# DPP attention stage: VectorE's step reordered, own-key products and value weighing moved to GpSimd

## The chip, the cores and the metric

One Trainium2 chip, one of its cores. Its engines are TensorE (PE; PEld is its loading of weights), VectorE (DVE), ScalarE (ACT), GpSimd (POOL) and SyncE (SP), which here only issues transfers. The metric is the device time of one execution in microseconds, the median of several runs.

## What is computed

A network of six residual layers over x of 32 images with 16 x 16 tokens and 192 features. The change lies in the third, an attention in which each token chooses among subsets of its best keys. Per image and head (12 heads of 16 features), cut to what matters:

```python
sim = where(arange(T) <= i, k @ q_i, -inf)
_, top_idx = top_k(sim, 8)
for comb in COMBS:              # 8 single slots, 28 pairs of slots
    K, V = k[idx], v[idx]       # own token first, then the chosen slots
    gram = einsum('cnd,cmd->cnm', K, K)
    score = log(det(gram) + 1e-6) / (s + 1)
    w = softmax(einsum('cnd,d->cn', K, q_i) / 4)
    out_s = einsum('cn,cnd->cd', w, V)
y = softmax(scores) @ outs      # v[i] where there is no valid subset
return y @ W_proj.T + b_proj
```

The Gram matrix needs the products of the own key with 8 chosen keys ("own-key products", 8 a head) and of the chosen keys with each other (28 a head).

## The kernel before

The whole of x stays in SBUF (`x_res`); the layers are phases that run one after the other. `dpp_attention_phase` takes the 32 images in turn. An image has 256 tokens, two tiles of 128 (t = 0, 1), and six steps i = 0 to 5: step i treats four heads of tile t = i // 3. For the first tile 128 keys are in question, for the second 256. A loop holds two images per turn.

Every engine has a `body(n, u, i, back, last)` that lists its work of step i; `back(lag)` names the step that lies `lag` steps back. There is no scheduler: each engine runs its list in the order written, and semaphores tie the lists together. The work of a step's four heads passes through these stages:

- TensorE `scores` (for the next step), VectorE `find` (the 8 best and their indices, into `idxm`), TensorE `turn_indices` (transpose into the PSUM tile `m_ps`), ScalarE's copy to `idxT`, and SyncE's two transfers, which spread the indices over all partitions (`spread`);
- one step later VectorE `compare` (`onehot`, one comparison for each 128 keys) and TensorE `gather`: for each of four heads 24 (t = 0) or 48 (t = 1) matmuls select keys, values and norms;
- two steps later ScalarE copies each head into `keys` and `values`, and VectorE `products` multiplies keys with each other and with the own key into `prod` and sums 36 x 16 products a head into `dots`;
- once per tile, three steps after its last: VectorE `det_stage` (ends with two operations that wait for ScalarE's squares), ScalarE's exponentials and logarithm; then `log_stage` (lag 4), `weigh_stage` (lag 5, which ends with `pv`, the values times their weights `alpha`), and `add_out` (lag 6).

So steps 2 and 5 hold `det_stage` and `add_out`, 0 and 3 `log_stage`, 1 and 4 `weigh_stage`. TensorE's part: `turn_output` (36 float32 transposes that also sum `pv`, lag 5, steps 1 and 4), ScalarE's copy to `yT`, `project` (lag 6, steps 2 and 5, into `m_ps`). The projections of the next image (`front`, eight units) stand at `UNITS = {1: (0, 1, 2), 2: (3, 4, 5), 3: (6, 7)}`.

VectorE's order in a step is find, stage, products with their sum, add_out, own_facts (step 4), compare. GpSimd makes the squares (step 4) and the low parts of the features (steps 0 and 1), each behind a comparison of VectorE.

## Time and profile before

| | us |
|---|---|
| median of 3 runs | 7386.73 (7384.81 to 7387.98) |
| profiled execution | 7385.3 |
| its span in the trace | 7383.7 |
| busy: PE / DVE / ACT / POOL | 5374.1 / 4801.8 / 2267.5 / 1465.3 |

The profile is of one execution. Busy time is the time in which at least one instruction of the engine runs; waits stand as idle time in front of an instruction, with the one that released it behind "<-". A timeline gives the start of an instruction, its duration and a count; successive instructions of an engine overlap by some 0.1 us, so a cost on a full engine is read from start to next start. The mean clock of TensorE in the whole span was 0.739 of full speed. The steps below are of one image in the middle of the phase, from 3002.15 to 3107.55 us.

### The profile page before, as it was taken

The page shows a single profiled execution, that of the slowest core. Times are in us where ns is not written, and L with a number is a line of the kernel's source. Part 1 is how long each engine was busy: PE and PEld are TensorE (multiplying, and loading weights), DVE is VectorE, ACT ScalarE, POOL GpSimd, SP SyncE. Part 2 cuts the span into 40 slices and gives each one's busy share as a digit, 9 for nine tenths or more (in the row PEclk, how much of TensorE's full clock was granted, in tenths as well). Part 3 has the DMA queues.
Part 4 walks back from the last instruction along what each step waited for, and adds up shares of the span by engine and source line. Part 5 has one row for each costly group of instructions (what it writes and reads, how often), then busy time and mean ns, then how long its engine had stood idle before and what let it go on. Part 6 is the DMA issues. An engine that isn't in the chain of part 4 may idle for free. (4 is left out here: it accounts for less than half of the span.)

```text
span 7383.7 us, 140420 instructions
## 1 busy us (share of the span) xinstructions
PE 5374.1 (73%) x47540; PEld 4011.0 (54%) x47541; DVE 4801.8 (65%) x10669; ACT 2267.5 (31%) x5906; POOL 1465.3 (20%) x1237
## 2 busy tenths in 40 slices
PE   6777768787787778777877787743594498439990
PEld 2333337655565556555655565533483376439990
DVE  5777762369999999899999989972364333312223
ACT  3443332233333333333333333322220133223330
POOL 2233321100000000000000000003425200264446
PEclk8777779966666666667666766665797799569995
DMA  3000000011111111111111111111222100211113
GB/s 130 7 7 7 5 6 0 7 59 59 63 61 65 59 59 65 59 59 65 59 65 59 59 65 59 65 54 37 73 76 73 35 0 15 66 61 47 45 44 104
DMA packets 139788, 369.63 MB, mean 50 GB/s; under 512 B 29250, under 2 KB 94539, under 8 KB 113588
## 3 DMA queue, kind: packets, MB, share of 16 engines
q1 hardware_dynamic: 105428, 283.72, 11.2%
q0 software_dynamic: 33792, 78.69, 3.4%
q8 instruction: 314, 5.14, 0.3%
q14 instruction: 254, 2.08, 0.1%
HBM read 286.83 MB, written 75.50 MB: 49 GB/s over the span
## 5 line engine op out<-in xcount | busy, mean ns | idle before, releaser
L2619 PE MATMUL l2a_g<-l2a_feat,l2a_onehot 128*128 128x33 bf16 x27648 | 789.0, 185 | 614.7 <-DVE l2a_onehot L2498 483.9
L2619 PEld LDWEIGHTS l2a_g<-l2a_feat,l2a_onehot 128*128 128x128 bf16 x27648 | 765.1, 101 | 698.0 <-issue 645.5
L2566 PE MATMUL l2a_s<-l2a_qkT 32*128 32x128 f32 (+1 forms) x1536 | 576.7, 464 | 0.0
L2490 DVE TENSOR_REDUCE l2a_dots<-l2a_prod 128x144 f32<-128x2304 f32 x192 | 490.2, 2553 | 6.7
L1898 PE MATMUL l_y<-l_hc,l_selT 128*96 128x512 f32 x384 | 300.4, 877 | 263.1 <-POOL l_hc L1736 262.6
L2231 ACT COPY l2a_keys<-l2a_g 128x128 f32<-128x128 f32 x768 | 204.7, 266 | 859.0 <-PE l2a_g L2619 838.3
L2481 DVE TENSOR_TENSOR l2a_prod<-l2a_keys 128x1536 f32<-128x1536 f32 x192 | 337.6, 1758 | 172.7 <-ACT l2a_values L2233 144.1
L2542 PE MATMUL l2a_a<-l2a_tT,l2a_wqk 96*96 96x256 f32 x1024 | 403.5, 579 | 21.5 <-ACT l2a_tT L2159 21.5
L1736 POOL TENSOR_TENSOR l_hc<-l_hs,l_bc 128x512 f32<-128x512 f32 x192 | 243.6, 1269 | 713.5 <-DVE l_hs L1803 712.3
L2591 PE MATMUL l2a_m<-main_ident,l2a_pv 128*96 128x128 f32 x2304 | 343.6, 322 | 51.5 <-DVEq L2435 51.5
L2591 PEld LDWEIGHTS l2a_m<-main_ident,l2a_pv 128*96 128x96 f32 x2304 | 336.9, 204 | 58.0 <-issue 53.8
L2271 POOL TENSOR_TENSOR l2a_rest_f<-l2a_feat 128x384 f32<-128x384 f32 x32 | 31.3, 979 | 1684.2 <-ACT l2a_feat L2172 1684.2
L2498 DVE TENSOR_SCALAR l2a_onehot<-l2a_spread,l2a_pos 128x4096 bf16<-128x4096 bf16 x288 | 359.8, 1277 | 0.2 <-DMA l2a_spread<-l2a_idx_rows 0.2
L2542 PEld LDWEIGHTS l2a_a<-l2a_tT,l2a_wqk 96*96 96x96 f32 x1024 | 257.7, 259 | 163.6 <-ACT l2a_tT L2159 35.2
L695 PE MATMUL l3f_expert_h<-l3f_tT,l3f_w_own 96*128 96x256 f32 x2592 | 333.6, 287 | 8.6 <-POOL l3f_w_own L652 6.7
L2566 PEld LDWEIGHTS l2a_s<-l2a_qkT 32*128 32x128 f32 x1536 | 293.9, 237 | 68.2 <-issue 0.6
L695 PEld LDWEIGHTS l3f_expert_h<-l3f_tT,l3f_w_own 96*128 96x128 f32 x2592 | 320.3, 191 | 9.2 <-issue 7.1
L759 DVE TENSOR_TENSOR l3f_tT<-l3f_expert_tp,l3f_tT 96x512 fp32r<-96x512 f32 x72 | 49.5, 687 | 421.5 <-ACT l3f_tT L726 421.5
L652 POOL TENSOR_TENSOR l3f_w_own<-l3f_w,l3f_w_own 96x1536 fp32r<-96x1536 f32 x72 | 252.8, 3512 | 325.5 <-DVE l3f_w_own L753 325.5
L735 ACT ACTIVATE l3f_hT<-l3f_expert_h,l3f_b 128x256 f32<-128x256 f32 x432 | 181.4, 471 | 379.4 <-PE l3f_expert_h L695 379.4
L710 PE MATMUL l3f_expert_y<-l3f_w,l3f_hT 128*128 x1728 | 292.6, 326 | 0.0
L1803 DVE TENSOR_TENSOR_SCAN l_hs<-l_dA,l_state,l_dBu 128x512 f32<-128x512 f32 x192 | 261.5, 1362 | 37.1 <-ACT l_dA L1686 28.7
(412 smaller groups left out, 11663.4 us busy)
## 6 DMA issues: line engine op xcount, KB each, us to landing
l2a_spread<-l2a_idx_rows SPq DMA_DIRECT2D x192, 1024.0 KB, 4.7
rows_in<-main_zeros SPq DMA_DIRECT2D x1, 13824.0 KB, 59.5
l2f_xg<-rows_in SPq DMA_DIRECT2D x72, 192.0 KB, 2.4
rows_out<-l2f_ys POOLq DMA_DIRECT2D x72, 192.0 KB, 2.4
l3f_xg<-rows_in SPq DMA_DIRECT2D x72, 192.0 KB, 2.4
rows_out<-l3f_ys POOLq DMA_DIRECT2D x72, 192.0 KB, 2.4
l3f_w<-in_l3f_w SPq DMA_DIRECT2D x2, 4608.0 KB, 33.1
l_xT<-in_l_xT SPq DMA_DIRECT2D x16, 384.0 KB, 3.9
```

Source lines behind the costliest of these rows:

```text
L652: nc.gpsimd.tensor_tensor(w1_own[:, u, 1, :, :], w1[:, :, bass.ds(e, 1), :].rearrange("p h a f -> p h (a f)"), w1_own[:, u, 0, :, :].bitca ...
L695: ins = nc.tensor.matmul(h_ps[b][:, c % 2, :], w1_own[:, u, wp, h, c * P:(c + 1) * P], tT[:, u, tp_, h, :], start=h == 0 and wp == tp_, st ...
L710: ins = nc.tensor.matmul(y_ps[u][:, t * C:(t + 1) * C], hT[:, u, c, t * P:(t + 1) * P], w2[:, c, bass.ds(e, 1), :].rearrange("p a c -> p ( ...
L1803: nc.vector.tensor_tensor_scan(hs[:, g % 2, :], dA[:, g % 2, :], dBu[:, g % 2, :], state[:, 0, g:g + 1], ALU.mult, ALU.add).then_inc(scan_ ...
L1898: nc.tensor.matmul(y_ps[:, :], selT[:, g, :], hc[:, g % 2, :], start=g == 0, stop=g == G - 1).then_inc(hc_used, 1)
L2481: nc.vector.tensor_tensor(every[:, :, SLOTS * HS:4 * SLOTS * HS].rearrange("p j (d x) -> p j d x", d=3), rows.unsqueeze(2).broadcast_to([P ...
L2490: nc.vector.tensor_reduce(dots[:, quad_of(s[2]), 0:NPROD], prod[:, :, :, :], AX.X, ALU.add).then_inc(S["dots_ready"], 1)
L2498: ins = nc.vector.tensor_scalar(onehot[:, kt, :], spread[:, :], pos[:, kt:kt + 1], None, ALU.is_equal)
L2542: ins = nc.tensor.matmul(o[0:HC, j * T:(j + 1) * T], wqk[:, h, 2 * (k - 1) + j, :], tT[:, h, :], start=h == 0, stop=h == 1)
L2566: nc.tensor.matmul(o, qkT[rows, u, j, t * P:(t + 1) * P], qkT[rows, u, 4 + j, 0:nk], start=True, stop=False, skip_group_check=True)
L2591: ins = nc.tensor.matmul(m_ps[0:HC, h * P:(h + 1) * P], pv[:, a, h * HC:(h + 1) * HC], consts["ident"], start=a == 0, stop=a == SLOTS)
L2619: ins = nc.tensor.matmul(o[:, a * FEAT:a * FEAT + 2 * HS + 1], onehot[:, kt, at:at + P], feat3[:, s[1], kt, part, h, 0:2 * HS + 1], start= ...
```

## The change

VectorE's step becomes find, stage, own_facts (step 4), compare, products, add_out, `det_end` (the last two operations of `det_stage`), sums. The own-key products go to GpSimd (`cross_products`, into a tile of their own with two buffers), and the sum is made in two instructions, of `prod` and of `cross_prod`. `keys` has two buffers. The weighing of the values goes from `weigh_stage` to GpSimd (`weigh_values`, three instructions, a step later), so `turn_output` moves from steps 1 and 4 to 2 and 5, and `project` into the middle of `gather` of the same step. GpSimd waits at each step for the products of VectorE's step before. ScalarE loads a table set with both logarithm and exponential once per two images in place of twice per tile, takes the logarithm at the head of its next step, and makes the `yT` copy ahead of its other tile work. The diff, cut:

```diff
-        keys = m.sb("keys", [P, QUAD, EXT, HS])
+        keys = m.sb("keys", [P, 2, QUAD, EXT, HS])
-        prod = m.sb("prod", [P, QUAD, NPROD, HS])
+        prod = m.sb("prod", [P, QUAD, NPROD - SLOTS, HS])
+        cross_prod = m.sb("cross_prod", [P, 2, QUAD, SLOTS, HS])
...
@@ ScalarE @@
+                def keep_tables():
+                    nc.scalar.add_instruction(mybir.InstLoadActFuncSet(name=nc.get_next_instruction_name(),
+                                                                       engine=mybir.EngineType.Activation,
+                                                                       act_func_set_id=LN_AND_EXP))
...
+                    if i == 0 and u == 1:
+                        keep_tables()
+                    if stage(back, LOGS):
+                        log_det(*stage(back, LOGS))
...
-                        act.wait_ge(S["dots_ready"], counted(q))
+                        if not (isinstance(q, int) and q < 2):
+                            act.wait_ge(S["dots_ready"], counted(q - 1))
...
+                    if stage(back, OUT):
+                        turned(*stage(back, OUT))
                     if stage(back, DET):
                         bend(*stage(back, DET))
                         logs(*stage(back, DET))
...
-                    if stage(back, WEIGH):
-                        turned(*stage(back, WEIGH))
@@ GpSimd @@
+                def weigh_values(n, u, t):
+                    r = n * 2 + t
+                    pool.wait_ge(S["alpha_ready"], counted(r + 1))
+                    pool.wait_ge(S["yT_psum"], counted(r))
+                    for h in range(0, H, 4):
+                        ins = nc.gpsimd.tensor_tensor(
+                            pv[:, 0:SLOTS, h * HS:(h + 4) * HS].rearrange("p a (h d) -> p h a d", h=4),
+                            values[:, t, h:h + 4, :, 0:HS],
+                            alpha[:, h:h + 4, :].unsqueeze(3).broadcast_to([P, 4, SLOTS, HS]), ALU.mult)
+                    ins.then_inc(S["pv_ready"], 1)
+
+                def cross_products(s):
+                    q, t = count_of(s), s[2] // QUADS
+                    pool.wait_ge(S["kv_ready"], counted(q * QUAD + QUAD))
...
+                    nc.gpsimd.tensor_tensor(cross_prod[:, s[2] % 2, :, :, :], keys[:, s[2] % 2, :, 0:SLOTS, :],
+                                            mine.unsqueeze(2).broadcast_to([P, QUAD, SLOTS, HS]), ALU.mult
+                                            ).then_inc(S["cross_ready"], 1)
...
-                    s = back(2)
-                    if s and ((nxt and i == 4) or (i < 2 and in_range(n))):
-                        pool.wait_ge(S["onehot_ready"], counted(count_of(s) + 1))
+                    if back(3):
+                        pool.wait_ge(S["prod_ready"], count_of(back(3)) + 1)
                         hold(pool, S["pool_held"])
+                    if stage(back, OUT):
+                        weigh_values(*stage(back, OUT))
...
+                    if back(2):
+                        cross_products(back(2))
@@ VectorE @@
+                def sums(s):
+                    q = count_of(s)
                     dve.wait_ge(S["prod_ready"], q + 1)
-                    nc.vector.tensor_reduce(dots[:, quad_of(s[2]), 0:NPROD], prod[:, :, :, :], AX.X, ALU.add
-                                            ).then_inc(S["dots_ready"], 1)
+                    nc.vector.tensor_reduce(dots[:, quad_of(s[2]), SLOTS:NPROD], prod[:, :, :, :], AX.X, ALU.add)
+                    dve.wait_ge(S["cross_ready"], counted(q + 1))
+                    nc.vector.tensor_reduce(dots[:, quad_of(s[2]), 0:SLOTS], cross_prod[:, s[2] % 2, :, :, :], AX.X,
+                                            ALU.add).then_inc(S["dots_ready"], 1)
...
-                    if back(2):
-                        products(back(2))
-                    if stage(back, OUT):
-                        add_out(*stage(back, OUT))
                     nxt = next_image(n, u, last)
                     if nxt and i == 4:
                         own_facts(*nxt)
                     if back(1):
                         compare(back(1))
+                    if back(2):
+                        products(back(2))
+                    if stage(back, OUT):
+                        add_out(*stage(back, OUT))
+                    if stage(back, DET):
+                        det_end(*stage(back, DET))
+                    if back(2):
+                        sums(back(2))
@@ TensorE @@
-                    if i % QUADS == 2 and not zero(n):
-                        pe.wait_ge(S["yT_ready"], counted(n * 2 + (i // QUADS) - 1))
...
                     for j in range(QUAD):
+                        if j == 2:
+                            between()
...
                     if stage(back, OUT):
-                        project(*stage(back, OUT), held)
+                        turn_output(*stage(back, OUT), held)
                     if nxt:
                         for k in UNITS.get(i, ()):
                             front(*nxt, k)
-                    if stage(back, WEIGH):
-                        turn_output(*stage(back, WEIGH), held)
+
+                    def between():
+                        if stage(back, OUT):
+                            project(*stage(back, OUT), held)
```

VectorE in step 2, before. `l2a_det` is the last operation of the determinant stage, `l2a_prod` the products, `main_x_res` is `add_out`, `l2a_onehot` the comparison:

```order
L2378 TENSOR_TENSOR l2a_det<-l2a_both,l2a_feat 128x12x32
L43 REGISTER_ALU
L2475 REGISTER_ALU
L2481 TENSOR_TENSOR l2a_prod<-l2a_keys 128x4x384
L2483 TENSOR_TENSOR l2a_prod<-l2a_keys 128x4x64
L2486 TENSOR_TENSOR l2a_prod<-l2a_keys,l2a_feat 128x4x128
L2490 TENSOR_REDUCE l2a_dots<-l2a_prod 128x4x36
L2441 ISA
L2441 TENSOR_TENSOR main_x_res<-l2a_m,main_x_res 128x192
L2495 ISA
L2498 TENSOR_SCALAR l2a_onehot<-l2a_spread,l2a_pos 128x4096
```

The same place after (`l2a_both` and `l2a_det` are `det_end`); behind it follow only the sum of `cross_prod` and the next step's `find`:

```order
L2551 TENSOR_SCALAR l2a_onehot<-l2a_spread,l2a_pos 128x4096
L2526 REGISTER_ALU
L2533 TENSOR_TENSOR l2a_prod<-l2a_keys 128x4x384
L2535 TENSOR_TENSOR l2a_prod<-l2a_keys 128x4x64
L2492 ISA
L2492 TENSOR_TENSOR main_x_res<-l2a_m,main_x_res 128x192
L2429 REGISTER_ALU
L2430 TENSOR_TENSOR l2a_both<-l2a_both,l2a_bent 128x384
L43 ISA
L2431 TENSOR_TENSOR l2a_det<-l2a_both,l2a_feat 128x12x32
L43 REGISTER_ALU
L2541 TENSOR_REDUCE l2a_dots<-l2a_prod 128x4x28
```

The comparison moved from the end of the step to ahead of the products; `add_out` and the end of the determinant stage stand between products and sums.

TensorE in step 2 before, behind the scores: `l2a_wp` and `l2a_bp` are `project`, `l2a_a` the front units, `l2a_g` the gather.

```order
L2568 MATMUL l2a_s<-l2a_mask_bf,l2a_ident_bf 128x128
L2601 MATMUL l2a_m<-l2a_wp,l2a_yT 128x192 x2
L2602 MATMUL l2a_m<-l2a_bp,l2a_ones_row 128x192
L2533 REGISTER_ALU
L2542 MATMUL l2a_a<-l2a_tT,l2a_wqk 96x256 x4
L2533 REGISTER_ALU
L2542 MATMUL l2a_a<-l2a_tT,l2a_wqk 96x256 x4
L2533 REGISTER_ALU
L2550 MATMUL l2a_a<-l2a_wtok,l2a_tT 128x384 x2
L2552 MATMUL l2a_a<-l2a_btok,l2a_ones_row 128x384
L2612 ISA
```

And after; `l2a_m<-main_ident,l2a_pv` is `turn_output`:

```order
L2646 MATMUL l2a_m<-main_ident,l2a_pv 96x128 x18
L2590 REGISTER_ALU
L2599 MATMUL l2a_a<-l2a_tT,l2a_wqk 96x256 x4
L2590 REGISTER_ALU
L2599 MATMUL l2a_a<-l2a_tT,l2a_wqk 96x256 x4
L2590 REGISTER_ALU
L2607 MATMUL l2a_a<-l2a_wtok,l2a_tT 128x384 x2
L2609 MATMUL l2a_a<-l2a_btok,l2a_ones_row 128x384
L2669 ISA
L2676 MATMUL l2a_g<-l2a_feat,l2a_onehot 128x33 x48
L2656 MATMUL l2a_m<-l2a_wp,l2a_yT 128x192 x2
L2657 MATMUL l2a_m<-l2a_bp,l2a_ones_row 128x192
```

`project` moved from behind the scores to the middle of the gather, and the output transposes stand ahead of the front units.

## Rows read from the trace of the kernel before

**Rows 1.** The page's part 1: busy us, share of the span, instructions of each engine.
```profile
PE 5374.1 (73%) x47540; PEld 4011.0 (54%) x47541; DVE 4801.8 (65%) x10669; ACT 2267.5 (31%) x5906; POOL 1465.3 (20%) x1237
```

**Rows 2.** Stretches of one image, steps 2, 3, 4, 5, 0, 1: busy us, clock, DMA.
```profile
3002.15:3019.73 17.58, 17.58 (x167) 13.38 (x166) 16.23 (x44) 7.43 (x22) 0.00 (x0) 0.79 0.16 62
3019.73:3033.57 13.84, 13.84 (x136) 9.08 (x134) 12.88 (x27) 7.45 (x23) 0.00 (x0) 0.87 0.22 78
3033.57:3055.01 21.44, 19.38 (x153) 13.03 (x151) 20.63 (x44) 3.82 (x18) 2.38 (x3) 0.59 0.14 50
3055.01:3074.50 19.49, 8.84 (x211) 7.44 (x211) 18.48 (x44) 6.89 (x19) 0.00 (x0) 0.75 0.16 58
3074.50:3090.72 16.22, 9.69 (x205) 7.94 (x205) 13.01 (x27) 6.51 (x20) 1.74 (x1) 0.61 0.20 69
3090.72:3107.55 16.83, 13.44 (x216) 10.62 (x217) 15.84 (x38) 4.00 (x17) 1.75 (x1) 0.60 0.16 65
```

**Rows 3.** VectorE's timeline, step 2: start us, us, line, operation, [idle before <-releaser].
```profile
3004.61 0.25 DVE L2354 TENSOR_TENSOR l2a_cross_n<-l2a_dots,l2a_inv_own 128x96 f32<-128x96 f32 x1
...
3011.69 0.56 DVE L2377 TENSOR_TENSOR l2a_both<-l2a_both,l2a_bent 128x384 f32<-128x384 f32 x1 [0.57 <-ACT l2a_bent L2194]
...
3013.07 1.76 DVE L2481 TENSOR_TENSOR l2a_prod<-l2a_keys 128x1536 f32<-128x1536 f32 x1 [0.23 <-DVE l2a_det L2378]
...
3015.08 0.68 DVE L2486 TENSOR_TENSOR l2a_prod<-l2a_keys,l2a_feat 128x512 f32<-128x512 f32 x1
3015.80 2.55 DVE L2490 TENSOR_REDUCE l2a_dots<-l2a_prod 128x144 f32<-128x2304 f32 x1
...
3018.53 1.28 DVE L2498 TENSOR_SCALAR l2a_onehot<-l2a_spread,l2a_pos 128x4096 bf16<-128x4096 bf16 x1
```

**Rows 4.** VectorE's timeline in steps 3, 4, 5 and 0 (same columns).
```profile
3027.17 1.76 DVE L2481 TENSOR_TENSOR l2a_prod<-l2a_keys 128x1536 f32<-128x1536 f32 x1 [0.66 <-ACT l2a_values L2233]
...
3043.41 1.75 DVE L2429 TENSOR_TENSOR l2a_pv<-l2a_values,l2a_alpha 128x1536 f32<-128x1536 f32 x1
...
3058.53 0.25 DVE L2354 TENSOR_TENSOR l2a_cross_n<-l2a_dots,l2a_inv_own 128x96 f32<-128x96 f32 x1
...
3083.13 1.76 DVE L2481 TENSOR_TENSOR l2a_prod<-l2a_keys 128x1536 f32<-128x1536 f32 x1 [2.91 <-ACT l2a_values L2233]
```

**Rows 5.** TensorE's timeline, end of step 1's work, then step 2's.
```profile
3004.02 4.09 PE L2591 MATMUL l2a_m<-main_ident,l2a_pv 128*96 128x128 f32 x36
...
3010.61 0.69 PE L2566 MATMUL l2a_s<-l2a_qkT 32*128 32x256 f32 x2
...
3013.68 1.59 PE L2601 MATMUL l2a_m<-l2a_wp,l2a_yT 96*128 96x192 f32 x4
...
3016.13 5.77 PE L2542 MATMUL l2a_a<-l2a_tT,l2a_wqk 96*96 96x256 f32 x16
...
3023.97 2.58 PE L2619 MATMUL l2a_g<-l2a_feat,l2a_onehot 128*128 128x33 bf16 x96
```

**Rows 6.** TensorE's timeline in steps 4 and 5.
```profile
3046.66 6.29 PE L2591 MATMUL l2a_m<-main_ident,l2a_pv 128*96 128x128 f32 x36
...
3060.62 0.48 PE L2566 MATMUL l2a_s<-l2a_qkT 32*128 32x128 f32 x2
...
3062.83 0.87 PE L2601 MATMUL l2a_m<-l2a_wp,l2a_yT 96*128 96x192 f32 x4
```

**Rows 7.** GpSimd's timeline in step 4.
```profile
3039.00 0.83 POOL L2271 TENSOR_TENSOR l2a_rest_f<-l2a_feat 128x384 f32<-128x384 f32 x1 [51.43 <-ACT l2a_feat L2172]
```

**Rows 8.** VectorE's timeline in steps 4 and 1: one line, beside and without GpSimd.
```profile
3039.07 1.18 DVE L2416 TENSOR_TENSOR l2a_skew<-l2a_ex,l2a_z 128x384 f32<-128x384 f32 x1
...
3095.33 0.55 DVE L2416 TENSOR_TENSOR l2a_skew<-l2a_ex,l2a_z 128x384 f32<-128x384 f32 x1
```

**Rows 9.** Groups of GpSimd by line: xcount | busy us, mean ns | idle before.
```profile
L1736 POOL TENSOR_TENSOR l_hc<-l_hs,l_bc 128x512 f32<-128x512 f32 x192 | 243.6, 1269 | 713.5 <-DVE l_hs L1803 712.3 <-PE l_y L1898 1.2
```

**Rows 10.** TensorE's timeline, last 25 of the 192 matmuls of one gather.
```profile
3081.64 0.87 PE L2619 MATMUL l2a_g<-l2a_feat,l2a_onehot 128*128 128x33 bf16 x25 [2.14 <-issue]
```

More of the change, by code:

```diff
@@ L1965 @@
 NPROD = 36
+LN_AND_EXP = 6
 def wrapped(ap, shift, depth):
@@ L2230, in body @@
                             h = s[2] % QUADS + QUADS * j
-                            nc.scalar.copy(keys[:, j, 0:SLOTS, :], src[:, :, 0:HS])
-                            nc.scalar.copy(keys[:, j, SLOTS:EXT, :], src[:, 0:EXT - SLOTS, 0:HS])
+                            nc.scalar.copy(keys[:, s[2] % 2, j, 0:SLOTS, :], src[:, :, 0:HS])
+                            nc.scalar.copy(keys[:, s[2] % 2, j, SLOTS:EXT, :], src[:, 0:EXT - SLOTS, 0:HS])
                             ins = nc.scalar.copy(values[:, t, h, :, :], src[:, :, HS:2 * HS + 1])
@@ L2260, in _ @@
                 split_high(0, 0)
+                keep_tables()
                 steps(act, body)
@@ L2264, in _ @@
             def _(pool):
-                for name in ("rest_ready split_ready square_ready").split():
+                for name in ("rest_ready split_ready square_ready pv_ready cross_ready").split():
                     pool.sem_inc(S[name], 1)
+                def weigh_values(n, u, t):
[11 more added lines that the diff above has]
+                    pool.wait_ge(S["kv_ready"], counted(q * QUAD + QUAD))
+                    hold(pool, S["pool_held"])
+                    if not (isinstance(q, int) and q < 2):
+                        pool.wait_ge(S["dots_ready"], counted(q - 1))
+                        hold(pool, S["pool_held"])
+                    mine = feat[:, s[1], t, quad_of(s[2]), 0:HS]
+                    nc.gpsimd.tensor_tensor(cross_prod[:, s[2] % 2, :, :, :], keys[:, s[2] % 2, :, 0:SLOTS, :],
+                                            mine.unsqueeze(2).broadcast_to([P, QUAD, SLOTS, HS]), ALU.mult
+                                            ).then_inc(S["cross_ready"], 1)
                 def squares(n, u):
@@ L2307, in _ @@
                 for name in ("own_ready scored idx_found idxm_ready onehot_ready dots_ready bent_ready diff_ready "
-                             "det_ready denom_ready shifted pv_ready x_added").split():
+                             "det_ready denom_ready shifted alpha_ready x_added").split():
                     dve.sem_inc(S[name], 1)
@@ L2342, in det_stage @@
                     r = n * 2 + t
-                    chain, link, send, tt = chained("first_chain", 22, r)
+                    chain, link, send, tt = chained("first_chain", 20, r)
                     TT = nc.vector.tensor_tensor
@@ L2375, in det_stage, with det_end @@
                     dve.sem_inc(S["diff_ready"], 1)
+                    chain.close()
+                def det_end(n, u, t):
+                    r = n * 2 + t
+                    chain, link, send, tt = chained("end_chain", 2, r)
+                    TT = nc.vector.tensor_tensor
+                    mine = feat[:, u, t, :, 2 * HS]
                     dve.wait_ge(S["squared"], counted(r + 1))
@@ L2403, in weigh_stage @@
                     r = n * 2 + t
-                    chain, link, send, tt = chained("third_chain", 18, r)
+                    chain, link, send, tt = chained("third_chain", 17, r)
                     TT = nc.vector.tensor_tensor
@@ L2475, in products @@
                     dve.wait_ge(S["kv_ready"], counted(q * QUAD + QUAD))
-                    dims = [list(x) for x in keys[:, :, :, :].ap]
-                    rows = keys[:, :, 0:SLOTS, :].rearrange("p j a f -> p j (a f)")
+                    key = keys[:, s[2] % 2, :, :, :]
+                    dims = [list(x) for x in key.ap]
+                    rows = key[:, :, 0:SLOTS, :].rearrange("p j a f -> p j (a f)")
                     far_rows = bass.AP(tensor=rows.tensor, offset=rows.offset + HS,
@@ L2603, in project, with gather @@
                                      stop=True).then_inc(S["proj_ready"], 1)
-                def gather(s):
+                def gather(s, between):
                     q, t = count_of(s), s[2] // QUADS
@@ L2638, in body @@
                             front(*nxt, k)
-                    if stage(back, WEIGH):
-                        turn_output(*stage(back, WEIGH), held)
+                    def between():
+                        if stage(back, OUT):
+                            project(*stage(back, OUT), held)
                     if back(1):
-                        gather(back(1))
+                        gather(back(1), between)
+                    else:
+                        between()
                 for k in range(8):
```

21 lines of the change are left out of this document (9 added, 12 removed).

## Prediction

> **What bounds the kernel now.** I read first the busy shares [rows 1]: TensorE 73%, VectorE 65%. They average six phases. The change touches only the DPP phase, which is 32 images of six steps, so I read that phase alone, as the six steps of one image [rows 2], counted from where VectorE's `find` starts. Their lengths are 17.58, 13.84, 21.44, 19.49, 16.22 and 16.83 us for steps 2, 3, 4, 5, 0, 1: 105.4 us an image. VectorE is busy for 16.23 of 17.58, 12.88 of 13.84, 20.63 of 21.44 and so on, 97 of the 105.4 us. In steps 2 and 3 TensorE shows no idle time at all (17.58 of 17.58, 13.84 of 13.84), at a granted clock of 0.79 and 0.87 of full speed; in step 5 it works 8.84 of 19.49 us. So VectorE sets the pace, with TensorE close behind in steps 2 and 3 and slack in 5 and 0. VectorE's few idle stretches end with ScalarE's copies of the gathered keys (2.91 us in step 0, 0.66 in step 3 [rows 4]) or its squares (0.57 in step 2 [rows 3]).
>
> **Work that leaves VectorE.** The own-key products cost 0.72 us from start to next start, 3015.08 to 3015.80 [rows 3], in each of six steps. Weighing the values costs 1.75 us [rows 4] in steps 1 and 4. The sum of 2304 elements becomes one of 1792 and one of 512. From 1536 elements in 1.76 us and 512 in 0.68 us [rows 3] an element costs 1.05 ns and an instruction 0.14 us, so the split adds 0.14 us; where nothing stands between products and sums, the sum now waits some 0.1 us for them: 0.25 us back per step.
>
> **Waits that leave.** Products stand behind the comparison now, a whole step after the one that released their gather, so ScalarE's copies should be there: 2.91 and 0.66 us go, less the 0.2 us that a finished chain costs ahead of the next operation ([rows 3], 0.23). ScalarE's two table loads per tile go too; they are off the path, behind the copies, and I count them as nothing.
>
> **Steps 0, 1, 3, 4**, by those terms: step 0 16.22 - 2.91 - 0.72 + 0.25 + 0.2 = 13.1; step 1 16.83 - 0.72 - 1.75 + 0.25 = 14.6; step 3 13.84 - 0.66 - 0.72 + 0.25 + 0.2 = 12.9; step 4 21.44 - 0.72 - 1.75 + 0.25 = 19.2.
>
> **What GpSimd costs VectorE.** No row shows these forms on GpSimd; the nearest is 512 elements in 1.27 us [rows 9]. The three instructions that weigh values take 3.8 us; they start with VectorE's sums, 2.7 us before a step ends, and end about 1.2 us into the next, ahead of TensorE's need. The own-key products take 1.27 us and start once the gather's copies are there. In steps 1 and 4 that is inside VectorE's two-input work. There the trace shows a price: an operation of 0.55 us took 1.18 beside a GpSimd product of 0.83 us [rows 7, 8], so 0.63 us lost. Nothing lost is one end, the whole 1.27 us the other; I take 0.6 us, by that row, in steps 1 and 4: 15.2 and 19.8. In steps 2 and 5 it falls into a wait, in 0 and 3 beside searches. A rule speaks against taking so little: the Trainium skill, "SBUF — State Buffer", section "SBUF: two separate sides", says that the two engines share a pair of ports as an exclusive lock for a whole instruction, and that the loser fully blocks. By the row the loss was most of the 0.83 us, which agrees; by the rule each product could cost 1.27 us, and the sum would be 1.3 us an image (40 us in all) higher.
>
> Saved in the four steps: 3.1 + 1.6 + 0.9 + 1.6 = 7.2 us.
>
> **What the change puts on the path.** Before, the values' transposes (`turn_output`) ran in steps 1 and 4 and `project` a step later, first thing behind the scores; `add_out` found its result ready. Now both are in the step of `add_out`, and in TensorE's order stand: index transpose, scores, `turn_output`, in step 2 also front units 3 to 5 of the next image, half a gather, then `project`. VectorE waits for it in `add_out`, and behind that wait are queued `det_end`, both sums and the next `find`, on whose indices TensorE's next step begins. So the list can't overlap the next step.
>
> Step 2 on TensorE, by start to next start: it begins when the indices are there, 3004.61 - 3002.15 = 2.5 us into the step [rows 2, 3]. Index transpose 0.2 (an estimate between the gather's 2.58 / 96 = 0.03 and the units' 5.77 / 16 = 0.36 a matmul), scores 3013.68 - 3010.61 = 3.1, transposes 4.1, units 3 to 5 3023.97 - 3016.13 = 7.8, half of the gather's 2.58 = 1.3, `project` 3016.13 - 3013.68 = 2.5 [rows 5]: 19.0 us, so ready at 21.5. VectorE's tail behind it: reduction and `add_out` 3018.53 - 3015.80 = 2.73, the split 0.14, `det_end` 3013.07 - 3011.69 = 1.38 [rows 3], a handover 0.1: 4.35. Step 2 takes 25.8 us, 8.2 more than 17.58. VectorE itself would be at `add_out` after 9.0 (`find` and determinant stage, 3011.69 - 3002.15 - 0.57) + 1.2 (comparison, 3019.73 - 3018.53) + 2.0 (products, 3015.08 - 3013.07) + 0.1 = 12.3, so it stands 9.2 us.
>
> Step 5: no front units. `find` of a second tile takes 3058.53 - 3055.01 = 3.5 [rows 2, 4]. Scores 3062.83 - 3060.62 = 2.2 [rows 6], transposes 4.1 to 6.3 [rows 5, 6]: TensorE is through at 3.5 + 0.2 + 2.2 + 4.1 = 10.0 (12.2), the comparison (two of 1.2) only at 3.5 + 6.5 + 2.4 = 12.4. From there half a gather of 192 (as the 96 of [rows 5]) 2.6, and `project` 1.5 (0.87 us for its first part [rows 6]) to 2.5, say 1.9: ready at 17.0; plus 4.35 gives 21.3, 1.9 more than 19.49.
>
> **The sum.** 8.2 + 1.9 - 7.2 = 2.9 us more per image. In 30 images that is 87; the first has neither wait, the last no front units behind its transposes: some 9 and 7 us less. 87 - 16 = 71 on the profiled execution's 7385.3 us, which lies 1.4 us below the median: 7385.3 + 71, about 7455 us. The work that VectorE loses is real; it is bought with a serial piece of TensorE.
>
> **Rivals.**
> *TensorE's clock carries it.* Faster. Step 2 had a granted clock of 0.79 [rows 2], a mean between its two levels (1.0 is 2.4 GHz, 0.5 is 1.2), and the same transposes took 4.09 or 6.29 us [rows 5, 6]. Transposes ahead of the units might find or leave it at the upper level. At full clock the 19.0 us shrink to 19.0 x 0.79 = 15 to 15.5, step 2 to 22.4 (+4.8), step 5 to 21.0 (+1.5), and with no loss to GpSimd the saving is 8.4: 2.1 us less per image, 7385.3 - 63 - 16 = about 7305. It decides at a list of some 16 us. For it: step 3 stood at 0.87. Against: step 4, whose list held a front unit, scores and the transposes like the new step 2, stood at 0.59 [rows 2].
> *The list costs more.* Transposes at 6.29 in step 2 (+2.2), a gather stalled before `project` in step 5 as one was by 2.14 us at its end [rows 10] (+2.1), `project` slow (+0.6), products blocking fully (+1.3): 9.1 more per image, 7385.3 + 273 - 16 = about 7640.
> *No wait at all.* If `project` came before VectorE needs it, steps 2 and 5 would be 12.3 + 4.35 = 16.7 and 18.9: 7.2 + 0.9 + 0.6 = 8.7 less per image, 7385 - 278 = about 7107. It needs a list of 10 us where even full clock gives 15; only a misread order could bring it.
> *They cancel.* A list of about 16.5 us, or smaller savings: within 15 us (0.2%, about what a measurement of this kernel can tell from no change) of 7387.
>
> **How the numbers follow.** Forecast case, 7402 to 7520: 0.50. Dearer list, up to 7640: 0.13. Cancel: 0.10. Clock, 7300 to 7372: 0.20. No wait: 0.07. Slower 0.63, same 0.10, faster 0.27. The range 7300 to 7620 leaves out the last case and the end of the dearer one.
>
> **What would show it.** Right: VectorE idle ahead of `add_out` (released by TensorE's product into `m`), some 9 us in step 2 and 2 to 3 in step 5, 300 us or more in all; step 2 about 26 us, steps 0 and 3 about 13; no VectorE wait for ScalarE's values; the weighing on GpSimd ended before `turn_output`; some 0.6 us longer two-input operations beside GpSimd in steps 1 and 4; VectorE's busy time down by 32 x (6 x 0.68 + 2 x 1.75 - 0.84) = 216 us. Wrong: `add_out` without idle ahead of it, or step 2 under 23 us. If steps 0 and 3 stay at 16 and 14, the wait for copies has only changed its name.

## The result, and the profile after

The changed kernel takes 7464.36 us (median of 6 runs, 7458.06 to 7472.76), the kernel before 7384.81 us (6 runs, 7384.28 to 7387.98). The ratio is 1.0108, with a 95% interval of 1.0095 to 1.0121: slower by 80 us, where 7455 was forecast. The profiled execution has a span of 7462.0 us.

Part 1 of its page, to be laid beside [rows 1]:

```profile
PE 5487.6 (74%) x47540; PEld 4064.7 (54%) x47541; DVE 4701.5 (63%) x10605; ACT 2106.3 (28%) x5792; POOL 1899.9 (25%) x1621
```

VectorE works 100 us less, GpSimd 435 us more, and the time is longer, so VectorE now stands idle for longer. The stretches of one image say where: steps 2, 3, 4, 5, 0, 1 as in [rows 2] (start and end, length, busy us of PE, PEld, DVE, ACT, POOL, clock, DMA share, GB/s):

```profile
3029.87:3055.41 25.54, 21.55 (x222) 16.23 (x218) 16.50 (x44) 8.93 (x36) 2.28 (x2) 0.86 0.11 43
3055.41:3068.36 12.95, 9.29 (x23) 5.20 (x23) 12.33 (x26) 2.06 (x4) 1.19 (x1) 0.50 0.20 82
3068.36:3088.19 19.83, 18.50 (x263) 11.63 (x261) 19.02 (x43) 3.45 (x17) 5.70 (x7) 0.50 0.16 54
3088.19:3110.85 22.66, 18.02 (x295) 15.56 (x295) 18.84 (x44) 9.00 (x32) 4.08 (x3) 0.73 0.15 52
3110.85:3124.00 13.15, 8.23 (x157) 6.59 (x157) 12.49 (x27) 4.54 (x15) 2.92 (x2) 0.53 0.24 82
3124.00:3139.59 15.59, 12.58 (x80) 8.73 (x81) 14.42 (x37) 3.39 (x12) 3.72 (x4) 0.58 0.21 70
```

Step 2 takes 25.54 us (17.58 before) with VectorE busy for 16.50 of them, and step 5 22.66 (19.49). The other four are shorter: 12.95, 19.83, 13.15, 15.59, where 13.84, 21.44, 16.22 and 16.83 stood. One image can mislead, so here are the means over some 28 images of each whole trace, from the first MAX8 of a step to that of the next. Forecasts stand in the second row; they were built on the one image of [rows 2].

| step | 0 | 1 | 2 | 3 | 4 | 5 | sum |
|---|---|---|---|---|---|---|---|
| before, mean | 16.24 | 16.74 | 18.29 | 14.17 | 21.40 | 19.50 | 106.34 |
| forecast after | 13.1 | 15.2 | 25.8 | 12.9 | 19.8 | 21.3 | 108.1 |
| after, mean | 13.12 | 15.58 | 25.23 | 12.96 | 19.83 | 22.46 | 109.17 |

The sum grew by 2.8 us an image (forecast: 2.9). The wait itself, in VectorE's timeline of step 2, which answers to [rows 3] (L2403 is an operation to come back to; the last two rows are the comparison and the wait of step 5):

```profile
3032.91 0.55 DVE L2402 TENSOR_TENSOR l2a_bent<-l2a_dots,l2a_cross_n 128x384 f32<-128x384 f32 x1
3033.50 1.13 DVE L2403 TENSOR_TENSOR l2a_away<-l2a_values,l2a_cross 128x96 f32<-128x96 f32 x1
...
3042.84 0.42 DVE L2535 TENSOR_TENSOR l2a_prod<-l2a_keys 128x256 f32<-128x256 f32 x1
3051.31 0.36 DVE L2492 TENSOR_TENSOR main_x_res<-l2a_m,main_x_res 128x192 f32 x1 [8.05 <-PE l2a_m L2657]
...
3099.35 2.48 DVE L2551 TENSOR_SCALAR l2a_onehot<-l2a_spread,l2a_pos 128x4096 bf16<-128x4096 bf16 x2 [0.32 <-DVE l2a_ex L2419]
...
3105.97 0.36 DVE L2492 TENSOR_TENSOR main_x_res<-l2a_m,main_x_res 128x192 f32 x1 [2.13 <-PE l2a_m L2657]
```

The same line as a group, over the whole phase:

```profile
L2492 DVE TENSOR_TENSOR main_x_res<-l2a_m,main_x_res 128x192 f32 (+1 forms) x64 | 22.9, 358 | 320.3 <-PE l2a_m L2657 320.3
```

`add_out` waits 320.3 us for `project`, and no wait for ScalarE's copies of the gathered keys is left on VectorE. The list on TensorE that it waits for, from the arrival of the indices on (compare [rows 5]; the last two rows are step 5, compare [rows 6]):

```profile
3032.47 0.23 PE L2636 MATMUL l2a_m<-l2a_ident_bf,l2a_idxm 128*32 128x128 bf16 x1 [0.32 <-DVE l2a_idxm L2520]
...
3036.65 6.36 PE L2646 MATMUL l2a_m<-main_ident,l2a_pv 128*96 128x128 f32 x36
3042.84 3.62 PE L2599 MATMUL l2a_a<-l2a_tT,l2a_wqk 96*96 96x256 f32 x16
3046.30 1.45 PE L2607 MATMUL l2a_a<-l2a_wtok,l2a_tT 96*128 96x384 f32 x4
...
3048.52 1.37 PE L2676 MATMUL l2a_g<-l2a_feat,l2a_onehot 128*128 128x33 bf16 x48
3049.74 0.90 PE L2656 MATMUL l2a_m<-l2a_wp,l2a_yT 96*128 96x192 f32 x4
3050.57 0.59 PE L2657 MATMUL l2a_m<-l2a_bp,l2a_ones_row 1*128 1x192 f32 x2
...
3095.69 5.86 PE L2646 MATMUL l2a_m<-main_ident,l2a_pv 128*96 128x128 f32 x36
3101.97 2.59 PE L2676 MATMUL l2a_g<-l2a_feat,l2a_onehot 128*128 128x33 bf16 x96 [0.42 <-DVE l2a_onehot L2551]
```

`project` starts 19.9 us into the step and VectorE goes on at 21.4; forecast were 19.0 and 21.5. The granted clock behind it in three pieces of that list: index transpose with scores, transposes of the values, units 3 and 4, after:

```profile
3032.47:3036.65 4.18, 4.18 (x13) 1.90 (x14) 3.92 (x13) 0.53 (x3) 1.50 (x1) 0.73 0.01 2
3036.65:3042.84 6.19, 6.19 (x37) 6.19 (x38) 5.80 (x10) 0.00 (x0) 0.00 (x0) 0.63 0.04 16
3042.84:3046.30 3.46, 3.46 (x19) 2.64 (x17) 0.42 (x2) 2.81 (x6) 0.00 (x0) 1.00 0.66 277
```

and the transposes and the units (one piece each) before:

```profile
3004.02:3007.95 3.93, 3.93 (x38) 3.92 (x36) 3.52 (x16) 0.83 (x2) 0.00 (x0) 1.00 0.45 183
3016.13:3021.90 5.77, 5.77 (x18) 4.10 (x18) 5.77 (x12) 0.83 (x2) 0.00 (x0) 0.63 0.21 58
```

In this pair of images the transposes and units 3 and 4 have changed places between the levels: 6.19 and 3.46 us now, 3.93 and 5.77 before, 9.65 against 9.70 together. That is not so in every image. In the very next one of the same trace the transposes of step 2 ran at full clock:

```profile
3145.96 4.12 PE L2646 MATMUL l2a_m<-main_ident,l2a_pv 128*96 128x128 f32 x36
...
3156.82 0.90 PE L2656 MATMUL l2a_m<-l2a_wp,l2a_yT 96*128 96x192 f32 x4
```

That step took 22.89 us (3139.59 to 3162.48). Of the 28 images 4 are like it, with steps of 22.4 to 22.9 us; in the other 24 the transposes took 5.75 to 6.86 us. Units 3 to 5 take 5.68 us in all 28, so nothing is paid back in the four.

GpSimd's timeline, own-key product and weighing:

```profile
3033.02 1.50 POOL L2306 TENSOR_TENSOR l2a_cross_prod<-l2a_keys,l2a_feat 128x512 f32<-128x512 f32 x1 [2.36 <-ACT l2a_values L2251]
...
3085.87 3.10 POOL L2292 TENSOR_TENSOR l2a_pv<-l2a_values,l2a_alpha 128x512 f32<-128x512 f32 x3 [6.81 <-DVE l2a_prod L2535]
```

The product lies right over VectorE's L2403 above, which took 1.13 us instead of 0.32. I call the difference the **excess**: the duration of a VectorE instruction that overlaps a GpSimd one, less the median of the same line without overlap. In the after trace it is 0.85, 0.81, 1.73 and 1.11 us an image in steps 1, 2, 4 and 5, about nothing in 0 and 3, and 145.7 us in all (sums over the DPP phase); before it was 36.4 us, almost all in step 4.

One wait that I had not looked for stands on ScalarE, in the middle of the phase (2500 to 4800 us):

```profile
L2249 ACT COPY l2a_keys<-l2a_g 128x128 f32<-128x128 f32 x504 | 140.0, 278 | 452.0 <-PE l2a_g L2676 223.5 <-POOL l2a_pv L2292 220.0
```

### The profile page after: what moved, and what is told of

It is laid out like the page before. It is cut to its first block and busy times, and to the rows that moved or that the text cites. A ratio compares the mean times of both kernels' runs of the same rounds, so it can differ in the third digit from the quotient of the medians.

```text
span 7462.0 us, 141645 instructions
## 1 busy us (share of the span) xinstructions
PE 5487.6 (74%) x47540; PEld 4064.7 (54%) x47541; DVE 4701.5 (63%) x10605; ACT 2106.3 (28%) x5792; POOL 1899.9 (25%) x1621
## 5 line engine op out<-in xcount | busy, mean ns | idle before, releaser
L2676 PE MATMUL l2a_g<-l2a_feat,l2a_onehot 128*128 128x33 bf16 x27648 | 817.2, 185 | 374.2 <-ACT l2a_values L2251 184.7
L2623 PE MATMUL l2a_s<-l2a_qkT 32*128 32x128 f32 (+1 forms) x1536 | 717.0, 565 | 0.0
L2306 POOL TENSOR_TENSOR l2a_cross_prod<-l2a_keys,l2a_feat 128x512 f32<-128x512 f32 x192 | 250.2, 1303 | 1206.5 <-DVE l2a_dots L2543 651.7
L2646 PE MATMUL l2a_m<-main_ident,l2a_pv 128*96 128x128 f32 x2304 | 384.7, 347 | 26.3 <-POOL l2a_pv L2292 25.9
L2623 PEld LDWEIGHTS l2a_s<-l2a_qkT 32*128 32x128 f32 x1536 | 357.9, 288 | 83.0
L2541 DVE TENSOR_REDUCE l2a_dots<-l2a_prod 128x112 f32<-128x1792 f32 x192 | 387.8, 2020 | 14.0 <-DVE l2a_det L2431 9.4
L2646 PEld LDWEIGHTS l2a_m<-main_ident,l2a_pv 128*96 128x96 f32 x2304 | 375.5, 225 | 26.8 <-issue 26.8
L2599 PE MATMUL l2a_a<-l2a_tT,l2a_wqk 96*96 96x256 f32 x1024 | 314.5, 476 | 21.5 <-ACT l2a_tT L2169 21.5
L2292 POOL TENSOR_TENSOR l2a_pv<-l2a_values,l2a_alpha 128x512 f32<-128x512 f32 x192 | 197.5, 1056 | 496.6 <-DVE l2a_prod L2535 476.4
L440 POOL DMA_INDIRECT rows_in<-l3f_dispatch_xn,l3f_dispatch_at x128 | 122.9, 960 | 646.6 <-ACT l3f_dispatch_xn L416 607.9
```

The lines of the kernel that those rows point to most:

```text
L2306: nc.gpsimd.tensor_tensor(cross_prod[:, s[2] % 2, :, :, :], keys[:, s[2] % 2, :, 0:SLOTS, :], mine.unsqueeze(2).broadcast_to([P, QUAD, SLO ...
L2541: nc.vector.tensor_reduce(dots[:, quad_of(s[2]), SLOTS:NPROD], prod[:, :, :, :], AX.X, ALU.add)
L2599: ins = nc.tensor.matmul(o[0:HC, j * T:(j + 1) * T], wqk[:, h, 2 * (k - 1) + j, :], tT[:, h, :], start=h == 0, stop=h == 1)
L2623: nc.tensor.matmul(o, qkT[rows, u, j, t * P:(t + 1) * P], qkT[rows, u, 4 + j, 0:nk], start=True, stop=False, skip_group_check=True)
L2646: ins = nc.tensor.matmul(m_ps[0:HC, h * P:(h + 1) * P], pv[:, a, h * HC:(h + 1) * HC], consts["ident"], start=a == 0, stop=a == SLOTS)
L2676: ins = nc.tensor.matmul(o[:, a * FEAT:a * FEAT + 2 * HS + 1], onehot[:, kt, at:at + P], feat3[:, s[1], kt, part, h, 0:2 * HS + 1], start= ...
```

## The experiments

My theory: the change loses because `project` ends a serial list of TensorE and VectorE's `add_out` waits for it with the next step's `find` queued behind; without that wait the change would be a gain. Rivals: the time went to contention with GpSimd, or to TensorE's clock.

### Project directly behind the transposes

```diff
                         turn_output(*stage(back, OUT), held)
+                        project(*stage(back, OUT), held)
...
-                        gather(back(1), between)
+                        gather(back(1), lambda: None)
```

> The changed kernel with `project` directly behind `turn_output`, ahead of the front units and the gather; nothing else differs. Theory (the wait in add_out is the serial list of TensorE): the list to `project` shrinks from 21.2 us into step 2 to about 2.75 + 4.2 + 5.9 + 0.6 + 1.4 = 14.8, step 2 from 25.2 to about 19.1, step 5 from 22.5 to about 19.7: 8.9 us less per image, about 7200 us. Rival (TensorE's total work is the bound, the wait only shows where it is paid): the units and the gather come later by as much, and the time returns as waits for ScalarE's values or for scores in step 3 and 0; above 7380 us.

Measured: 7243.4 us, ratio 0.982 [0.9804, 0.9836]. On TensorE `project` now starts 13.6 us into this step 2 and VectorE's wait has shrunk (TensorE, then VectorE):

```profile
3042.83 6.18 PE L2646 MATMUL l2a_m<-main_ident,l2a_pv 128*96 128x128 f32 x36
3049.56 0.89 PE L2656 MATMUL l2a_m<-l2a_wp,l2a_yT 96*128 96x192 f32 x4 [0.55 <-ACT l2a_yT L2229]
...
3051.11 0.36 DVE L2492 TENSOR_TENSOR main_x_res<-l2a_m,main_x_res 128x192 f32 x1 [1.82 <-PE l2a_m L2657]
```

The mean step 2 is 18.56 us instead of 25.23, and the wait in `add_out` 53.0 us in all instead of 320.3. One place in TensorE's list is worth 221 us and turns a loss of 1.1% into a gain of 1.8%. It fell 43 us short of what I expected. That lies in step 5, whose mean is 21.39 us and not 19.7: there `det_end` now runs beside a GpSimd instruction in 24 of the 32 images (shown under "Both"), and the whole excess rose from 146 to 188 us.

### add_out last

```diff
-                    if stage(back, OUT):
-                        add_out(*stage(back, OUT))
                     if stage(back, DET):
                         det_end(*stage(back, DET))
                     if back(2):
                         sums(back(2))
+                    if stage(back, OUT):
+                        add_out(*stage(back, OUT))
```

> The changed kernel with add_out behind det_end and sums, as the last work of VectorE's step. Theory: the 3.9 us of det_end and sums fall into the wait of step 2 and some 2.5 of them into that of step 5, about 6.4 us less per image, about 7275 us; VectorE still idles some 4 to 5 us ahead of add_out in step 2. Rival (TensorE's total work is the bound): the wait grows by what was moved and the time stays at 7464 us.

Measured: 7301.5 us, 0.990 [0.9883, 0.9917]. With 3.8 us of VectorE's work (3051.59 to 3055.41 in the changed kernel's timeline) moved ahead of the wait, the wait fell to 103.9 us and the mean step 2 to 21.08. The time is 26 us above the 7275 expected; the excess in step 5 rose here too, by some 0.7 us an image. The result confirms the other half of the account: what counted was the work queued behind `add_out`.

### Both

The two edits above in one kernel.

> Both: project directly behind turn_output, and add_out last. Theory: project is ready 14.8 us into step 2 and add_out asks at about 17: no wait, steps 2 and 5 fall to VectorE's own 17.5 and 19.8, 10.4 us less per image than the changed kernel, about 7150 us, faster than both kernels. Rival (TensorE's total work): not under 7350 us.

Measured: 7207.8 us, 0.9768 [0.9752, 0.9785]. The wait in `add_out` is gone (12.4 us), yet the time is 58 us above what I expected. Step 5 has most of it, with a mean of 20.96 us where 19.8 was expected. VectorE first, then GpSimd:

```profile
3192.75 0.55 DVE L2430 TENSOR_TENSOR l2a_both<-l2a_both,l2a_bent 128x384 f32<-128x384 f32 x1
3193.34 2.12 DVE L2431 TENSOR_TENSOR l2a_det<-l2a_both,l2a_feat 128x384 f32<-128x384 f32 x1
...
3193.30 1.74 POOL L2322 TENSOR_TENSOR l2a_rest_f<-l2a_feat 128x816 f32<-128x816 f32 x1 [11.23 <-ACT l2a_feat L2188]
```

The last operation of `det_end` took 2.12 us instead of 0.56 beside a GpSimd instruction of 1.74; it is lengthened like this in 16 of the 32 images. GpSimd starts it when VectorE's products end; in the changed kernel VectorE then stood in `add_out` and nothing was lost. The wait had covered the contention. The whole excess is 191 us.

### The values weighed on VectorE again

`weigh_values` gone, its product back in `weigh_stage`, `turn_output` in steps 1 and 4, `project` ahead of the front units; the rest as in the changed kernel. A diff cut:

```diff
+                    link(TT(pv[:, 0:SLOTS, :].rearrange("p a (h d) -> p h a d", h=H), values[:, t, :, :, 0:HS],
+                            alpha[:, :, :].unsqueeze(3).broadcast_to([P, H, SLOTS, HS]), ALU.mult))
...
-                        weigh_values(*stage(back, OUT))
...
+                    if stage(back, WEIGH):
+                        turn_output(*stage(back, WEIGH), held)
```

> The changed kernel with the weighing of the values back on VectorE in weigh_stage, turn_output back in steps 1 and 4 and project first behind the scores; own-key products, order of VectorE and table loads stay changed. Theory: no wait in add_out, steps 2 and 5 at about 17 and 19, steps 1 and 4 longer by 1.75 us each: some 8 us less per image than the changed kernel, about 7225 us. Rival (TensorE's total work, or the order of comparison and products itself, makes the kernel slower): 7400 us or more.

Measured: 7333.5 us, 0.9934 [0.9917, 0.9951]. Faster than before, so the change without the moved weighing does pay, but by a third of what I expected. No wait of note is left (8.2 us in `add_out`). The excess is 228 us, the highest but one of all runs: with no waits to fall into, GpSimd's instructions met VectorE's two-input work in every step (0.36, 0.85, 0.93, 0.86, 1.83, 2.29 us in steps 0 to 5). In step 5 `det_end` was hit in 31 of the 32 images.

### Sums first

`project` early, and VectorE's order products, sums, `det_end`, `add_out`, to take `det_end` away from GpSimd's instruction.

```diff
                         products(back(2))
-                    if stage(back, OUT):
-                        add_out(*stage(back, OUT))
-                    if stage(back, DET):
-                        det_end(*stage(back, DET))
                     if back(2):
                         sums(back(2))
+                    if stage(back, DET):
+                        det_end(*stage(back, DET))
+                    if stage(back, OUT):
+                        add_out(*stage(back, OUT))
```

> The version with project directly behind turn_output, and VectorE's order compare, products, sums, det_end, add_out, so that what GpSimd starts behind the products runs beside the sums and not beside det_end. The version with add_out last ran at 7208 us, and in its step 5 an operation of det_end took 2.1 us instead of 0.56 beside GpSimd's 1.74 us. Theory: 1.5 us less in step 5, about 45 us in all: 7160 us. Rival (the logarithm behind the later det_end, or TensorE, takes it back): 7200 us or more.

Measured: 7241.8 us, 0.9809 [0.9792, 0.9825]: 34 us slower than "both", where I expected it faster. The excess of step 5 did fall (1.09 us an image instead of 1.73). But VectorE's timeline has a new gap, once per turn of the loop:

```profile
3213.35 0.36 DVE L2492 TENSOR_TENSOR main_x_res<-l2a_m,main_x_res 128x192 f32 x1 [0.27 <-DVE l2a_det L2431]
3216.80 0.89 DVE L2504 MAX8 l2a_top<-l2a_s 128x8 f32<-128x128 f32 x4 [3.09 <-issue]
```

Over the whole run, as a group:

```profile
L2504 DVE MAX8 l2a_top<-l2a_s 128x8 f32<-128x128 f32 (+1 forms) x768 | 220.6, 349 | 47.2 <-issue 41.2 <-PE l2a_s L2625 5.5 <-DVE l2a_det L2431 0.5
```

In "both" the same entry is 9.8 us. Per turn that is 0.7 us where the turn ends in sums of 2.0 and 0.7 us and `add_out`, and 2.9 where it ends in three short operations. The other runs agree: with a sum of 2.0 or 2.55 us among the last three operations of a turn the entry is 8.5 to 12.2 us in every one, and it is absent in the kernel before, whose turn ends in two comparisons of 1.28 us. My reading is that coming round the loop takes time which long work already issued hides; no run was made to test that. The own-key products also slipped in steps 0 and 3, with an excess of 0.54 and 0.52 us there (0.33 and 0.42 in "both").

### Own-key products on VectorE again

```diff
-                    if back(2):
-                        cross_products(back(2))
...
+                    nc.vector.tensor_tensor(prod[:, :, 0:SLOTS, :], key[:, :, 0:SLOTS, :],
+                                            mine.unsqueeze(2).broadcast_to([P, QUAD, SLOTS, HS]), ALU.mult
+                                            ).then_inc(S["prod_ready"], 1)
...
-                    nc.vector.tensor_reduce(dots[:, quad_of(s[2]), SLOTS:NPROD], prod[:, :, :, :], AX.X, ALU.add)
+                    nc.vector.tensor_reduce(dots[:, quad_of(s[2]), 0:NPROD], prod[:, :, :, :], AX.X, ALU.add
```

> The changed kernel with the own-key products back on VectorE, as the last of its products, and one sum of 36 products a head; GpSimd keeps the weighing of the values. Theory (a GpSimd product beside VectorE's two-input work costs VectorE most of its own length, 0.8 us as the trace of the changed kernel shows): steps 0 and 3 gain 0.5 us each, steps 1 and 4 lose the 0.85 us and gain 0.5, steps 2 and 5 are set by TensorE: nothing on balance, 7450 to 7475 us. Rival (the products on GpSimd are nearly free): 0.47 us more in four steps, 60 us, about 7520 us.

Measured: 7449.5 us, 1.0088 [1.0071, 1.0105], against 1.0108 for the changed kernel: 15 us less. The two intervals overlap, though all four runs (7421.0 to 7453.5) lie below the lowest of the changed kernel (7458.1). Taking this part of the change back costs nothing, while the excess fell to 48 us: its saving and its contention together are not what the change lost by. The wait in `add_out` is 266.2 us, but this trace is of the run of 7421.0 us, and in it the transposes of step 2 ran at full clock in 13 of 28 images, not 4. That is why its mean step 2 is 23.35 us; its wait and this step are not to be laid beside the changed kernel's.

### Own-key products twice

```diff
+                    nc.gpsimd.tensor_tensor(spare[:, :, :, :], keys[:, s[2] % 2, :, 0:SLOTS, :],
+                                            mine.unsqueeze(2).broadcast_to([P, QUAD, SLOTS, HS]), ALU.mult
+                                            ).then_inc(S["twice"], 1)
+                    pool.wait_ge(S["twice"], q + 1)
```

> The changed kernel in which GpSimd makes each own-key product twice, first into a spare tile: 1.2 us more of GpSimd per step, nothing else. Theory (VectorE stands for the whole of a GpSimd product that falls beside its two-input work): 1.2 us more in steps 1 and 4 each, nothing in 2 and 5, which wait for TensorE anyway: 7464 + 30 x 2.4 = about 7535 us. Rival (half of it, as three short instructions in a row showed): about 7500. Rival (no contention): 7464.

Measured: 7558.3 us, 1.0237 [1.022, 1.0254]. 94 us more for 192 further products of 1.28 us, on an engine with 75% idle time: 0.49 us each on the kernel's path. The excess grew by 100 us (to 245.4), which is the size of the whole difference. The expected 7535 comes near that only in its sum. It had 1.2 us in steps 1 and 4 each; the means of steps 0 to 5 grew by 0.64, 0.91, 0.52, 0, 0 and 0.88. In step 4 nothing was lost, and step 5, which the theory had left out, lost 0.88: its gather started 0.8 us later, since it waits for VectorE's comparison (more on this below).

### Automatic table loads

The hand-written table loads of ScalarE left out, so that two come per tile again.

```diff
-                    if i == 0 and u == 1:
-                        keep_tables()
```

> The changed kernel without the hand-written table loads: ScalarE loads a table twice per tile again, 1.28 us each. Theory (they are off the path): 7464 us, within 15. Rival (the logarithm or the copies behind a load are late): up to 2 x 1.28 us in steps 0 and 3 each, 7464 + 80 to 160.

Measured: 7464.2 us, 1.0104 [1.0087, 1.0121], with 128 loads of 1.28 us instead of 18. The table loads are off the path, as the prediction counted them.

### Both, with the own-key products on VectorE

If contention is what is left in "both", then taking back the part that causes it should pay now that no wait hides it.

> e7_both (project directly behind turn_output, add_out last) and in addition the own-key products back on VectorE as in e4_own_key_on_vector. In e7_both no wait in add_out is left, so 0.47 us of VectorE's own work per step (0.72 for the product, less the split sum's 0.25) comes back at full price: 2.8 us an image. Against it stands what the product on GpSimd costs VectorE. Theory (VectorE loses nearly the whole time of a GpSimd instruction in two-input work): e7's excess of 6.0 us an image beside GpSimd falls to about 2.4 (e4 had 1.5, det_end beside split_rest adds 0.9), so 0.8 us less an image, 7208 - 25 = about 7183. Rival (the excess is not a cost on the path, or the product's move was a real saving once the wait is gone): 2.8 us more an image, 7208 + 84 = about 7292.

Measured: 7172.3 us (7164.15 to 7182.21), 0.9718 [0.9705, 0.9731]: the best version, 2.8% faster than the kernel before and 3.9% faster than the changed one. The excess is 31.9 us instead of 191, so 5.0 us an image less for 2.8 of VectorE's own work, 2.2 in favour; the step means of the profiled runs give 1.7 an image, the median times 35.5 us, or 1.1. The sign and the size of the theory hold, and the rival's 7292 is far off. It pays most in step 5 (19.72 instead of 20.96), where `det_end` now ends just ahead of GpSimd's instruction (VectorE first, then GpSimd):

```profile
3165.80 0.56 DVE L2416 TENSOR_TENSOR l2a_det<-l2a_both,l2a_feat 128x384 f32<-128x384 f32 x1
...
3166.43 1.74 POOL L2309 TENSOR_TENSOR l2a_rest_f<-l2a_feat 128x816 f32<-128x816 f32 x1 [15.73 <-ACT l2a_feat L2187]
```

### Both, with GpSimd's split later

```diff
-                    if i == 0 and in_range(n):
-                        split_rest(n, u)
                     if i == 1 and in_range(n):
                         split_low(n, u)
                     if back(2):
                         cross_products(back(2))
+                    if i == 0 and in_range(n):
+                        split_rest(n, u)
```

> e7_both, and GpSimd's split_rest stands behind the own-key product of step 0 in its list, not ahead of it, so that it no longer starts when VectorE's products of step 5 end. Theory (the last operation of the determinant stage took 2.12 us instead of 0.56 because GpSimd's 1.74 us instruction blocked it): split_rest now falls beside VectorE's searches, which were not slowed in any run; det_end is back at 0.56 in step 5 and the time falls by 0.9 to 1.5 us an image, 7208 - 28 to 45 = 7163 to 7180. Rival (the blocking only moves): split_rest meets the two-input work of step 0 and the time stays at 7208 +- 8.

Measured: 7242.0 us, 0.9813 [0.9799, 0.9826]: 34 us slower than "both". The rival had the move but not its price. `det_end` is indeed back at 0.56 us in all 64 cases, and step 5 at 20.21 us (20.96). But the instruction now blocks the end of `find`, VectorE first, then GpSimd:

```profile
3113.85 0.88 DVE L2517 TENSOR_SCALAR l2a_gone<-l2a_idx,l2a_pos 128x32 f32<-128x32 uint32 x1
3114.76 1.66 DVE L2520 SCALAR_TENSOR_TENSOR l2a_idxm<-l2a_gone,l2a_idx 128x32 bf16<-128x32 f32 x1
...
3113.51 1.19 POOL L2306 TENSOR_TENSOR l2a_cross_prod<-l2a_keys,l2a_feat 128x512 f32<-128x512 f32 x1 [16.33 <-ACT l2a_values L2251]
3114.65 1.73 POOL L2322 TENSOR_TENSOR l2a_rest_f<-l2a_feat 128x816 f32<-128x816 f32 x1
```

Two operations of 0.24 and 0.19 us on 32 elements took 0.88 and 1.66, and TensorE's indices come out of the second. Step 0 grew from 13.45 to 15.15 us. The contention moved, and to a dearer place.

## Why the prediction was right

**The wait of `add_out`: right.** Expected were 300 us or more; measured 320.3. Moving either end of it gave back 221 and 163 us of the changed kernel's time, so it is shown to be the cause.

**The serial list in step 2: right in its sum, by terms that cancelled.** 16.5 us from the indices to `project` were forecast, 17.3 measured in the image shown and 16.9 in the mean. The transposes were taken at 4.1 us and took 5.93 in the mean, as the rival of the dearer list had them in part; units 3 to 5 were taken at 7.8 and took 5.7 (3048.52 - 3042.84). I had carried each duration over from a place where the clock happened to be 1.00 or 0.63, and in the new order both were otherwise. The scores took 4.0 us (3032.63 to 3036.65), at a clock of 0.73, instead of 3.1. `project` with its bias took 1.4 us instead of 2.5. All that left step 2 at 25.23 us, forecast 25.8. That these errors nearly cancelled is luck.

**The clock rival: its mechanism was there, its sum was not.** The clock in step 2 of the image shown rose from 0.79 to 0.86, and units and `project` did run at 1.00 behind the transposes. But in most images scores and transposes lost more than that gave. In four of 28 the rival came true: a list of 14.1 us and steps of 22.4 to 22.9, where it had 15 to 15.5 and 22.4. What decides between the two the runs do not show.

**Step 5: the undersized term.** 22.46 us, not 21.3. The prediction had VectorE's comparison set the gather's start, at 12.4 us. It does so in 24 of 28 images (the gather's row above waits 0.42 us for `l2a_onehot`), but the comparison ends at 13.8 in the mean, and the gather starts at 14.0, or 1.6 us later than forecast; less 0.5 for the shorter `project`, that is 1.1 of the missing 1.2. The larger part of the lateness, some 1 us, is the excess of this step: the own-key product falls on the determinant stage ahead of the comparison, and I had it fall into a wait. It is not the whole price, because the transposes were late as well: they start at 7.5 us and end at 13.5, where 10.0 to 12.2 were forecast, so without any excess the gather could start only 0.5 us earlier. Two runs bear this out. With no excess in step 5 (own-key products on VectorE) the comparison ends at 12.8 and the gather starts with the end of the transposes, at 13.5; with the products made twice the comparison ends at 14.6, and TensorE stands 1.43 us for it.

**Steps 0, 1, 3, 4: right.** 13.12, 15.58, 12.96, 19.83 for 13.1, 15.2, 12.9, 19.8. The waits for ScalarE's copies went entirely, and did not come back under another name. Of the 0.4 us missing in step 1, 0.25 are the contention, which I took at 0.6 and which was 0.85; in step 4 it had been there before (1.12 of the 1.73 us).

**Contention: right in kind, too small in place.** I had it in steps 1 and 4 alone. It is in 2 and 5 as well, where the own-key product does not fall into the wait but into the determinant stage. In step 2 this cost nothing, since VectorE waits later for TensorE anyway; in step 5 it cost about 0.5 us. VectorE's busy time fell by 100 us, not 216: the excess grew by 109 of the missing 116. The row behind the estimate showed 0.63 us lost beside 0.83 [rows 7, 8]; in the changed kernel L2403 lost 0.81 where the two ran side by side for 1.02 us (3033.50 to 3034.52), and in "both" L2431 lost 1.56 beside 1.74. The Trainium skill, "SBUF — State Buffer", section "SBUF: two separate sides", has the loser blocked for the whole instruction. These rows come close to that. The doubled product lost 0.49 us of 1.28 in the mean over all steps, because not every product met such work; searches and sums on VectorE were not lengthened in any run.

**Weighing on GpSimd.** 3.1 us for the three, not 3.8, and over before the transposes. What I missed is ScalarE, whose copies for a tile's first heads wait until the weighing has read `values`: 220 us in the stretch shown. It did not set the time: in the best kernel the same wait is longer (314.8 us in the same stretch), and no VectorE wait follows from it.

**Sum.** Step 5 gave 1.1 us an image more than thought, step 2 (against its mean of 18.29 before, not 17.58) 1.3 less, so 2.8 us an image came out where 2.9 were forecast. That 80 us were measured and not 71 lies at the edges: I took 16 us off for the first and the last image, but the phase, from its first MAX8 to that of its last step, grew by 82 us (3352.9 to 3435.2), nearly 30 times 2.8. The rest of the span became 4 us shorter.

## What to carry to other kernels

When work moves to a later place, write down the whole list that the engine behind it runs before the result is ready, and what is queued behind the instruction that waits for it; here one call three lines higher in TensorE's list was worth 3% of the kernel. GpSimd's idle time is no free capacity beside a busy VectorE: reckon with up to the whole length of each of its instructions as lost to VectorE, unless it falls beside searches, sums or a wait. Reckon again after a wait is removed, because the wait may have been what hid it. Where the granted clock differs between places, a duration read in one place is not that of the other: take both levels as bounds, and read more than one image.
